# The second layer as two chains of two batches, half a layer apart, with other load and gate orders ahead of it

## The chip, the cores and the metric

The kernel runs on one core of a Trainium2 chip. The time is the device time of one execution in microseconds (us); before the change the median of three runs is 1864.62 us (1864.16 to 1864.63). Smaller is better.

## The reference

Four batches of 256 tokens of 512 values (1024 tokens, 8 tiles of 128) go through two layers, all in 32-bit floats.

Layer 0 adds to the hidden states a gated feed-forward block (RMS norm, 28 passes over 14 tiles of 128 hidden values for two halves of the tokens) and a Mamba2 block (projection, short convolution, chunked scan, gated norm, output product). The second layer, cut to what matters:

```python
h = x @ Win.T + bin                       # 512 -> 64 values for each token
for layer in range(4):
    y = silu(layernorm(h))                # over the 64 values
    y = sconv(y)                          # a recurrence over 256 tokens, done with cos/sin tables and two scans
    h = h + y * sc_lin
    y = silu(layernorm(h) @ W1.T + b1)    # 64 -> 256
    h = h + y @ W2.T + b2                 # 256 -> 64
out = layernorm(h) @ Wout.T + bout        # 64 -> 512
```

Beside it a linear product, `x @ (W * mask).T` (512 to 512), is taken of the same normalized tokens, and both are added to the running total.

## The kernel before

**Order.** Each engine has one hand-written queue: SP issues all DMAs, PE is TensorE, DVE VectorE, ACT ScalarE, POOL GpSimd. Semaphores tie the queues. Three stretches follow one another: the feed-forward block (28 passes of `up_gate(n)` and `down(n)`), the Mamba2 block (16 rounds of `double`, each of 10 steps q, the first two of which handle the two state projections), and the second layer.

**The feed-forward block.** For pass n PE runs `up_gate(n)` (24 matmuls, L1321) and `down(n-1)` (12 matmuls, L1332). The weights of pass n are loaded by `ffn_loads(n)` on SP (gate and up, L230, then down, L235), rounded by ACT (L562) and split by DVE (`low_gate_up`, L910). SP's queue ahead of pass 16 holds a wait for the last of 15 links of the step sizes' chain (L262, DVE L973 and L974), and two stores of their sums (`cs_rows`, L262 and L263). At pass 14 DVE also adds the first half's result to the total (`ffn_half(0)`, L933), which `down(14)` on PE waits for; in DVE's queue it stands behind `low_gate_up(16)`.

**The first round of the Mamba2 block.** PE runs projection 0, `down(27)`, bias transposes, gate 0, projection 1, gate 1, projection 2. Gate 1 (L1360) writes the PSUM bank of gate 0, and so waits for DVE's `gate(0)` (L1044), which needs ACT's `gate_tanh(0)` (L684). ACT's queue has that behind `decay` of chunks 0 and half of 1 (L678), the latter of which waits for a DMA of decay rows and POOL's masking (L372).

**The second layer.** The 64 values of h lie on the partitions, 64 for one half of the tokens and 64 for the other; `s` (0 or 1) chooses the batch within the half, so a 128x256 tile holds batches s and 2+s. Every step runs for s = 0 and then s = 1. `hs` in SBUF holds h. The steps: normalize tokens (`normalize2`, L1163), transpose (`xn2_transposes`, L1489), copy (L783), `enter` (L1498) makes h, DVE adds the bias. A norm is `center` (PE, L1526: h times I minus mean), squares and a copy (ACT, L796 and L798), `variances` (PE, L1532), plus eps (DVE, L1206), power (POOL, L541), `spreads` (PE, L1541), and a product (DVE, L1210). After the first norm of a layer come a tanh and an affine copy (ACT, L804 and L805), then DVE's chain L1238, L1242, two scans for each s (L1246), L1249, L1252 and L1255, which adds to `hs`. After the second norm come `up` (PE, L1561), activations on ACT (L815, L817) and DVE (L1227), products (DVE, L1223), `down_l1` (PE, L1568) and DVE's addition to `hs` (L1268). The linear product (`linear`, L1547, four matmuls of 512 columns for each token tile) is put between these steps, two tiles a layer in two PSUM banks; DVE adds it (L1214). At the end `output` (L1606) makes eight tiles, DVE adds each to the total (L1273) and SP stores it (L332).

Of the kernel before, what the change touches and what calls it, by code (L numbers as in the profile page):

```python
# [11 lines left out]
ALU = mybir.AluOpType  # L12
# [31 lines left out]
OUT_BANKS = [4, 5, 6, 7, 0, 2, 4, 5]  # L44
OUT_TILES = [4 * half + 2 * s + blk for s in range(2) for blk in range(2) for half in range(2)]
# [8 lines left out]
def program(nc, hid, in_wT, conv_par, norm_par, out_wT, dt_bias, neg_a, d_row, ln_w,  # L54
# [3 lines left out]
    with ctx:  # L58
# [15 lines left out]
        def at(name, offset, shape, dt=F32):  # L74
# [33 lines left out]
        hpar = sb("hpar", [128, 2])  # L108
        lpar_all = sb("lpar_all", [128, DEPTH, 12])
# [12 lines left out]
            "geo_step trig_step trig_stored lin_loaded w_loaded trig_loaded l1_masked cmat_ready half_ready rstd1_ready ln2T_done ln2T_copied h0_done h0_ready hc_done hcs_done sqr_done var_done ve_done rs_ready spread_done n_done v_done tz_done z_done xc_done scan_done y1_done y3_done h_done hb_done lin_done lin_added bias_added up_done fv_done hv_done ht_done hh_done dn_done h2_done r_ready b1_mm b1_added b1_ready w1_scaled bt_mm bt_ready wout_scaled out_done out_ready "  # L122
# [16 lines left out]
        x_loaded = [sem(f"x_loaded{n}") for n in range(3)]  # L139
        block = ctx.enter_context(nc.Block())  # L140
# [27 lines left out]
        win = at("win", WX_HI + 10240, [KT, DIM])[:]  # L168
# [3 lines left out]
        w2_all = at("w2_all", WX_LO + 4096, [DEPTH, 128])[:]  # L172
        wout = at("wout", WX_LO + 6144, [HID])[:]
        bout_row = at("bout_row", WX_LO + 8192, [HID])[0:1, :]
        hs, hb, hsq, hn, htz, hv = (at(n, WG_HI + 2048 * k, [2, SEQ])[:] for k, n in enumerate("hs hb hsq hn htz hv".split()))
        hx, hu = at("hx", WG_HI + 12288, [2, 2, SEQ])[:], at("hu", WG_LO + 8192, [2, 2, SEQ])[:]
        xn2_t = [at(f"xn2_t{n}", WG_LO + 2048 * n, [HID])[:] for n in range(4)]
# [6 lines left out]
        UP = ((4, 6), (2, 0))  # L184
        DOWN = 4, 3
# [12 lines left out]
        def _(sp):  # L198
# [60 lines left out]
            ffn_pairs(5, 8)  # L259
            sp.wait_ge(S["dt_dve"], DT_LINKS)  # L260
# [3 lines left out]
            for n in range(8, FT):  # L264
                for slot in range(2):
                    ffn_loads(2 * n + slot, slot)
                if n >= 9:
                    load_x(0, 2 * (n - 9))
                    load_x(0, 2 * (n - 9) + 1)
                    load_g(0, n - 9)  # L270
# [9 lines left out]
            def load_tail(t):  # L280
# [4 lines left out]
                elif t == 5:  # L285
                    sp.dma_start(lin_mask[:], lin_maskT.rearrange("(k p) n -> p k n", p=128)).then_inc(S["lin_loaded"], 16)
                    for dst, src in ((w1_all[:], w1T), (w2_all[:], w2T), (wout[:], wout_T), (bout_row, bout)):
                        sp.dma_start(dst, src).then_inc(S["w_loaded"], 16)
# [40 lines left out]
            sp.dma_start(trig[:], trig_d).then_inc(S["trig_loaded"], 16)  # L329
            for i, j in enumerate(OUT_TILES):  # L330
                sp.wait_ge(S["out_ready"], i + 1)
                sp.dma_start(out[j * 128:(j + 1) * 128, :], total[:, j, :]).then_inc(S["out_stored"], 16)  # L332
# [4 lines left out]
        def _(pool):  # L337
# [196 lines left out]

            power_rows(4, 6, 2)
            power_rows(6, 8, 3)

            def power(n):
                for s in range(2):
                    pool.wait_ge(S["ve_done"], 2 * n + s + 1)  # L540
                    nc.gpsimd.tensor_tensor(lstat[:, 2 + s, :], lstat[:, s, :], minus_half.to_broadcast([128, 4]), ALU.pow).then_inc(S["rs_ready"], 1)  # L541

            for l in range(DEPTH):
                power(2 * l)
                power(2 * l + 1)
                if l == 0:
                    pool.wait_ge(S["bt_ready"], 1)
                for j in (2 * l, 2 * l + 1):
                    pool.wait_ge(S["lin_added"], j + 1)
# [5 lines left out]
        def _(act):  # L555
# [229 lines left out]
            for j in range(4):  # L785
                copy_xn2T(j)
# [880 lines left out]
```

## Time and profile before

| | |
|---|---|
| median of three runs | 1864.62 us |
| the profiled execution, its time | 1866.79 us |
| its span, first to last instruction | 1865.0 us |
| mean granted TensorE clock | 0.986 |
| PE busy | 1807.4 us, 97% |
| DVE busy | 1350.3 us, 72% |
| ACT busy | 1164.1 us, 62% |
| POOL busy | 767.0 us, 41% |

The profile is of one execution. Its clock figure is the share of TensorE's full speed that was granted: 1.0 is 2.4 GHz and 0.5 is 1.2 GHz, and a figure between them is a mean over a stretch that holds both. The views used are the page, the chain that ended last (in order of time), the timeline of all engines, tables of busy time by stretch, and groups of instructions by line and shape. On PE each product of 32-bit floats shows as two matmul instructions, so one matmul of the code has x2 in a row. A row of the timeline gives the start, the length from first start to last end, the engine, the line, the operation and the count, and in brackets the idle time before it.

### The profile page before, as it was taken

The page shows a single profiled execution, that of the slowest core. Times are in us where ns is not written, and L with a number is a line of the kernel's source. Part 1 is how long each engine was busy: PE and PEld are TensorE (multiplying, and loading weights), DVE is VectorE, ACT ScalarE, POOL GpSimd, SP SyncE. Part 2 cuts the span into 40 slices and gives each one's busy share as a digit, 9 for nine tenths or more (in the row PEclk, how much of TensorE's full clock was granted, in tenths as well). Part 3 has the DMA queues.
Part 4 walks back from the last instruction along what each step waited for, and adds up shares of the span by engine and source line. Part 5 has one row for each costly group of instructions (what it writes and reads, how often), then busy time and mean ns, then how long its engine had stood idle before and what let it go on. Part 6 is the DMA issues. An engine that isn't in the chain of part 4 may idle for free.

```text
span 1865.0 us, 26595 instructions
## 1 busy us (share of the span) xinstructions
PE 1807.4 (97%) x9448; PEld 1406.5 (75%) x9448; DVE 1350.3 (72%) x1871; ACT 1164.1 (62%) x2410; POOL 767.0 (41%) x692
## 2 busy tenths in 40 slices
PE   6998997999999999999999999999999999999887
PEld 5787886787777777777877777777777777777544
DVE  6475446787778786978697768777877787778555
ACT  3352445677676766776686768676866676756333
POOL 4511232356335623562464346433733463323221
PEclk9999999999999999999999999999999999999988
DMA  4233442344234423442343234333532452333001
GB/s 139 72 120 96 142 143 82 119 127 151 71 132 138 147 69 130 130 142 79 114 157 114 86 125 154 100 108 118 159 96 91 142 160 73 113 109 117 5 1 46
DMA packets 172645, 206.01 MB, mean 110 GB/s; under 512 B 11617, under 2 KB 116449, under 8 KB 172386
## 3 DMA queue, kind: packets, MB, share of 16 engines
q1 hardware_dynamic: 172514, 204.32, 35.0%
q8 instruction: 76, 1.25, 0.3%
q14 instruction: 55, 0.45, 0.1%
HBM read 200.35 MB, written 3.93 MB: 110 GB/s over the span
## 4 chain that ended last, share of the span: by engine, by line
PE 91%; DVE 4%; ACT 1%; DMA 1%; issue 1%; POOL 0%; SPq 0%; POOLq 0%; DVEq 0%; ACTq 0%
PE PS L1350 24%; PE PS L1360 18%; PE PS L1406 18%; PE PS L1393 10%; PE PS L1321 8%; PE PS L1332 4%; PE PS L1371 3%; PE PS L1381 1%; DMA xb_raw<-up_wT_in 1%; PE PS L1526 1%; PE PS L1417 1%; PE PS L1561 1%; DVE hu L1246 1%; PE PS L1541 1%; DVE acc L1025 1%
## 5 line engine op out<-in xcount | busy, mean ns | idle before, releaser
L1025 DVE SCALAR_TENSOR_TENSOR acc<-PS,par_all,acc 128x510 f32<-128x510 f32 (+2 forms) x480 | 356.1, 742 | 197.6 <-ACT acc L658 193.2
L678 ACT ACTIVATE E<-csb,bias_t 128x256 f32<-128x256 f32 (+1 forms) x1024 | 381.3, 449 | 84.9 <-PE PS L1393 81.9
L345 POOL TENSOR_TENSOR wo_lo<-wo_raw,wo_hi 128x512 fp32r<-128x512 f32 x128 | 164.8, 1287 | 488.7 <-ACT wo_hi L702 488.7
L1040 DVE TENSOR_TENSOR E<-E,cbm 128x768 f32<-128x768 f32 x256 | 295.7, 1165 | 0.0
L1350 PE MATMUL PS<-xn_hi,wx_hi 128*128 128x512 f32 x640 | 265.5, 415 | 3.3 <-DVE acc L1025 3.3
L1350 PE MATMUL PS<-xn_lo,wx_hi 128*128 128x512 f32 x640 | 250.7, 392 | 0.0
L1350 PE MATMUL PS<-xn_hi,wx_lo 128*128 128x512 f32 x640 | 249.8, 390 | 0.0
L363 POOL TENSOR_TENSOR sqsum<-sqsum,sq 128x512 f32<-128x512 f32 x112 | 150.8, 1347 | 180.0 <-ACT sq L697 180.0
L1360 PE MATMUL PS<-xn_hi,wg_hi 128*128 128x512 f32 x512 | 211.1, 412 | 6.3 <-DVE sg L1044 6.3
L1406 PE MATMUL PS<-wo_hi,yn_hi 128*128 128x512 f32 x512 | 202.7, 396 | 1.8 <-DVE yn_lo L1059 1.2
L1360 PE MATMUL PS<-xn_hi,wg_lo 128*128 128x512 f32 x512 | 200.9, 392 | 0.0
L1360 PE MATMUL PS<-xn_lo,wg_hi 128*128 128x512 f32 x512 | 199.8, 390 | 0.0
L1406 PE MATMUL PS<-wo_hi,yn_lo 128*128 128x512 f32 x512 | 199.6, 390 | 0.0
L1406 PE MATMUL PS<-wo_lo,yn_hi 128*128 128x512 f32 x512 | 199.3, 389 | 0.0
L1393 PE MATMUL PS<-E,xT 128*64 128x256 f32 (+1 forms) x2048 | 196.1, 333 | 1.3 <-ACT xT L669 0.9
L664 ACT ACTIVATE thc<-acc 128x512 f32<-128x512 f32 x160 | 100.9, 631 | 153.3 <-DVE acc L1025 153.3
L658 ACT ACTIVATE acc<-PS,par_all 128x512 f32<-128x512 f32 x160 | 124.5, 778 | 113.6 <-PE PS L1350 113.6
L1393 PEld LDWEIGHTS PS<-E,xT 128*64 128x64 f32 x2048 | 126.5, 136 | 85.0 <-issue 44.7
L345 POOL TENSOR_TENSOR wx_lo<-wx_raw,wx_hi 128x512 fp32r<-128x512 f32 x80 | 108.0, 1350 | 153.6 <-ACT wx_hi L600 153.6
L372 POOL TENSOR_SCALAR_AFFINE_SELECT csb<-csb 128x1024 f32<-128x1024 f32 x128 | 141.0, 1102 | 46.1 <-DMA csb<-cs_rows 44.9
L1049 DVE SCALAR_TENSOR_TENSOR PS<-xs,par_all,PS 128x512 f32<-128x512 f32 x128 | 96.2, 752 | 85.1 <-PE PS L1393 85.1
L1350 PEld LDWEIGHTS PS<-xn_hi,wx_hi 128*128 128x128 f32 x640 | 120.0, 187 | 46.3 <-issue 17.5
(172 smaller groups left out, 3353.4 us busy)
## 6 DMA issues: line engine op xcount, KB each, us to landing
csb<-cs_rows SPq DMA_DIRECT2D x128, 768.0 KB, 5.1
wo_raw<-out_wT_in SPq DMA_DIRECT2D x128, 256.0 KB, 2.7
wx_raw<-in_wT_in SPq DMA_DIRECT2D x80, 256.0 KB, 2.9
wg_raw<-in_wT_in SPq DMA_DIRECT2D x64, 256.0 KB, 2.9
xb_raw<-gate_wT_in SPq DMA_DIRECT2D x28, 256.0 KB, 3.0
xb_raw<-up_wT_in SPq DMA_DIRECT2D x28, 256.0 KB, 3.3
dw_raw<-down_wT_in SPq DMA_DIRECT2D x28, 256.0 KB, 2.6
out<-total SPq DMA_DIRECT2D x8, 256.0 KB, 2.3
```

The source lines that it names most:

```text
L345: nc.gpsimd.tensor_tensor(lo, value, hi.bitcast(F32), ALU.subtract).then_inc(done, 1)
L363: nc.gpsimd.tensor_tensor(sqsum[:], sqsum[:], sq[:], ALU.add).then_inc(S["sqs_done"], 1)
L372: nc.gpsimd.affine_select(own, own, [[0, 4], [0, 2], [1, 128]], ALU.is_ge, masked, base=0, channel_multiplier=-1).then_inc(S["cs_masked"], 1)
L658: nc.scalar.activation(acc[:, t % 2], by_batch(PS[:, BX, :]), ACT.Identity, bias=tap_par(d, t, 4), scale=tap_par(d, t, 3)).then_inc(S["id_ ...
L678: a = nc.scalar.activation(E[:, c % 2, b, h, ROWS[s]], csb[:, c % 2, h, b, ROWS[s]], ACT.Exp, bias=bias_t[:, 4 * (d % 2) + 2 * b + s, GH * ...
L1025: nc.vector.scalar_tensor_tensor(out=dst, in0=by_batch(PS[:, BX, :])[:, :, 0:SEQ - k], scalar=tap_par(d, t, 3 - k), in1=dst, op0=ALU.mult, ...
L1040: nc.vector.tensor_tensor(E[:, c % 2, b], E[:, c % 2, b], m, ALU.mult).then_inc(S["sc_done"], 1)
L1321: a = mm(PS[:, 4 + 2 * slot + u, :], xb[:, slot, hw, k, u * 128:(u + 1) * 128], (nx_hi, nx_lo)[hx][:, k, half * HALF:(half + 1) * HALF], s ...
L1350: a = mm(PS[:, BX, :], (wx_hi, wx_lo)[hw][:, t, k, :], (xn_hi, xn_lo)[hx][:, k, p * HALF:(p + 1) * HALF], start=k == 0 and n == 0, stop=k ...
L1360: a = mm(PS[:, BG, :], (wg_hi, wg_lo)[hw][:, c, k, :], (xn_hi, xn_lo)[hx][:, k, p * HALF:(p + 1) * HALF], start=k == 0 and n == 0, stop=k ...
L1393: a = mm(PS[rows, BY, b * SEQ + s * 128:(b + 1) * SEQ], xT[:, c % 2, 2 * b + s, rows], E[:, c % 2, b, h, ROWS[s]], start=s == 0, stop=s == ...
L1406: a = mm(PS[:, BO + j, :], (yn_hi, yn_lo)[hy][:, c % 2, j * 128:(j + 1) * 128], (wo_hi, wo_lo)[hw][:, c % 2, :], start=c == 0 and n == 0, ...
```

## The change

- **Loads.** SP issues the weight loads of passes 16 and 17 ahead of the wait for the step sizes and the two `cs_rows` stores.
- **First gate.** In the first round ACT's `gate_tanh(0)` stands right behind the biases, ahead of all `decay`; DVE's `gate(0)` stands behind the first `silu` instead of behind the second projection's taps.
- **Chains.** The second layer is cut into chain x = 0 (batches 0 and 1) and x = 1 (batches 2 and 3), each a 128x256 tile. Chain 1 runs half a layer behind chain 0: in stage t one chain does a norm and the scan half while the other does a norm and the feed-forward half.
- **Centred sum alone.** `Win`, `W2` and the biases are centred once (`center_columns`, four small sums on PE), so that h is kept with its mean taken off, in a PSUM bank of each chain (`ACC`). `center` goes; instead `carry` (identity times the saved copy) restarts the bank, and `phase` (centring matrix times sc_lin/2, two matmuls over `hx`) and `down_l1` accumulate on it. DVE's L1252, L1255, L1268, L1227 and ACT's L829 go.
- **Edges.** `normalize2(0)` to `(3)` move from behind `gated` into the last step of the last round; the transposes and copies of tiles 0 to 3 move between the last output products; the biases of the layer are made between these. `linear` has one bank (`LIN`) instead of two, and the pair of `UP` banks is shared by the chains. The outputs of chain 0 are made while chain 1 does its last half layer.

```diff
@@ SP
             ffn_pairs(5, 8)
+            ffn_loads(16, 0)
+            ffn_loads(17, 1)
             sp.wait_ge(S["dt_dve"], DT_LINKS)
...
-            for n in range(8, FT):
+            for n in range(9, FT):
@@ ACT, first round
                             biases()
+                            gate_tanh(d, 0)
+                        else:
+                            conv_tanh(d, 1)
                         decay(d, q, 0)
-                        if q == 1:
-                            gate_tanh(d, 0)
-                            conv_tanh(d, 1)
                         decay(d, q, 1)
@@ ACT, second layer
+            for t in range(1, 2 * DEPTH):
+                first = t % 2
+                square_l1(first, t - first)
+                square_l1(1 - first, t - 1 + first)
+                half_silu(first, (t - first) // 2)
+                hidden_act(1 - first, (t - 1 + first) // 2)
+            square_l1(0, 2 * DEPTH)
+            square_l1(1, 2 * DEPTH - 1)
+            hidden_act(1, DEPTH - 1)
+            square_l1(1, 2 * DEPTH)
@@ DVE, last step of the last round
+                    elif last and q == 9:
+                        for j in range(4):
+                            normalize2(j)
@@ DVE, second layer
+            for t in range(1, 2 * DEPTH):
+                p, m = t % 2, 1 - t % 2
+                var_eps(p, t - p)
+                var_eps(m, t - m)
+                add_linear(t - 1)
+                normed(p, t - p)
+                normed(m, t - m)
+                phase_z(p, (t - p) // 2)
+                phase_scans(p, (t - p) // 2)
+                hidden(m, (t - m) // 2, 0)
+                hidden(m, (t - m) // 2, 1)
+            var_eps(0, 2 * DEPTH)
+            var_eps(1, 2 * DEPTH - 1)
+            add_linear(TT - 1)
+            normed(0, 2 * DEPTH)
+            normed(1, 2 * DEPTH - 1)
+            add_output(0, 2)
+            hidden(1, DEPTH - 1, 0)
+            hidden(1, DEPTH - 1, 1)
+            add_output(2, 4)
+            var_eps(1, 2 * DEPTH)
+            normed(1, 2 * DEPTH)
+            add_output(4, TT)
@@ PE, second layer
+            x_transposes(e, CT - 1)
+            pe.wait_ge(S["sg_ready"], CT * PAIRS)
+            xn2_transposes(0)
+            xn2_transposes(1)
+            out_product(e, CT - 3)
+            within(e, CT - 1)
+            xn2_transposes(2)
+            xn2_transposes(3)
+            out_product(e, CT - 2)
...
+            out_product(e, CT - 1, range(2))
+            pe.wait_ge(S["b1_added"], 2)
+            square_sums(e, last=True)
+            out_product(e, CT - 1, range(2, 4))
...
+            for t in range(1, 2 * DEPTH):
+                p, m = t % 2, 1 - t % 2
+                variance(p, t - p)
+                variance(m, t - m)
+                linear(t - 1, (KT - 1,))
+                spread(p, t - p)
+                spread(m, t - m)
+                up(m, (t - m) // 2)
+                carry(m, t - m)
+                carry(p, t - p)
+                pe.wait_ge(S["lin_added"], t)
+                linear(t, range(KT - 1))
+                phase(p, (t - p) // 2)
+                down_l1(m, (t - m) // 2)
```

New on PE: `carry(x, n)` is one matmul of 256 columns with 128x128 weights, `phase(x, l)` two such. `variance(m)` waits, besides for its squares, for the other chain's `var_eps`, as both write one bank.

## Rows read from the trace of the kernel before

**Rows 1.** Busy time by stretch: us; PE, PEld, DVE, ACT, POOL (instructions); clock, DMA share, GB/s.
```profile
1740.00:1770.00 30.00, 26.17 (x130) 13.91 (x128) 15.95 (x33) 11.47 (x24) 6.42 (x6) 0.94 0.00 1
...
1797.00:1824.00 27.00, 22.54 (x108) 13.10 (x104) 15.51 (x33) 9.18 (x20) 6.44 (x6) 0.81 0.00 1
```
**Rows 2.** The chain that ended last (start, length, what): starts of first and last norm.
```profile
1744.97 1.27 PE PS L1526 x4
...
1850.36 1.23 PE PS L1526 x4
```
**Rows 3.** The timeline around feed-forward pass 16.
```profile
149.62 0.39 PE L1321 MATMUL PS<-nx_hi,xb 128*128 128x512 f32 x1
...
163.09 0.77 PE L1332 MATMUL PS<-dw_hi,h_hi 128*128 128x512 f32 x1 [4.93 <-DVE total L933]
```
**Rows 4.** The chain that ended last, same stretch, and one row of a steady round.
```profile
153.98 4.43 DMA xb_raw<-up_wT_in
...
163.09 5.46 PE PS L1332 x12
...
174.38 2.72 PE PS L1332 x12
...
321.20 2.95 PE PS L1350 x12
```
**Rows 5.** The timeline of the Mamba2 block's first round.
```profile
274.47 2.88 ACT L678 ACTIVATE E<-csb,bias_t 128x256 f32<-128x256 f32 x8
...
275.53 0.39 PE L1360 MATMUL PS<-xn_hi,wg_lo 128*128 128x512 f32 x1
...
278.68 0.78 ACT L658 ACTIVATE acc<-PS,par_all 128x512 f32<-128x512 f32 x1 [1.32 <-PE PS L1350]
279.49 2.31 DVE L1025 SCALAR_TENSOR_TENSOR acc<-PS,par_all,acc 128x510 f32<-128x510 f32 x3 [3.89 <-ACT acc L658]
...
284.10 0.62 ACT L664 ACTIVATE thc<-acc 128x512 f32<-128x512 f32 x1
...
284.97 0.79 PE L1360 MATMUL PS<-xn_hi,wg_hi 128*128 128x512 f32 x1 [6.33 <-DVE sg L1044]
...
295.66 0.50 PE L1350 MATMUL PS<-xn_hi,wx_hi 128*128 128x512 f32 x1 [1.91 <-DVE acc L1025]
```
**Rows 6.** The timeline of the third layer of four (layer 2).
```profile
1802.75 5.42 PE L1547 MATMUL PS<-lin_w,xn2T 128*128 128x512 f32 x12
...
1804.59 0.42 DVE L1238 SCALAR_TENSOR_TENSOR hv<-htz,hv 128x256 f32<-128x256 f32 x1 [0.56 <-ACT hv L805]
...
1809.91 0.75 DVE L1252 TENSOR_TENSOR hx<-hx 128x256 f32<-128x256 f32 x2
...
1811.11 2.07 PE L1526 MATMUL PS<-hs,cmat 128*128 128x256 f32 x4 [2.95 <-DVE hs L1255]
...
1821.69 1.88 DVE L1223 SCALAR_TENSOR_TENSOR ffh<-fft,ffv 128x512 f32<-128x512 f32 x3
```
**Rows 7.** The timeline of the last feed-forward half, the last norm and the outputs.
```profile
1843.76 2.68 PE L1561 MATMUL PS<-hn,w_all 64*128 64x256 f32 x16
...
1848.41 1.94 PE L1568 MATMUL PS<-ffh,w_all 128*64 128x256 f32 x12 [0.61 <-DVE ffh L1223]
...
1851.02 0.38 ACT L796 ACTIVATE hsq<-PS 128x256 f32<-128x256 f32 x1 [2.19 <-PE PS L1526]
...
1855.17 0.42 DVE L1210 TENSOR_TENSOR hn<-hn,PS 128x256 f32<-128x256 f32 x1 [0.56 <-PE PS L1541]
...
1858.40 3.68 DVE L1273 TENSOR_TENSOR total<-total,PS 128x512 f32<-128x512 f32 x6 [0.35 <-PE PS L1606]
```
**Rows 8.** The timeline of the way into the second layer.
```profile
1730.40 1.04 PE L1489 MATMUL PS<-ident,xn_t 128*128 128x128 f32 x8
...
1734.70 1.94 PE L1498 MATMUL PS<-xn2T,win 128*64 128x256 f32 x8
...
1752.36 1.12 PE L1585 MATMUL PS<-wout,blp 64*128 64x512 f32 x2
```

More of the change, by code:

```diff
@@ L1130, in double @@
                     silu(d, q)
+                    if q == 0 and not after_first:
+                        gate(d, 0)
                     if last and q in (5, 6):
@@ new lines, in carry, with phase @@
+            def carry(x, n):
+                pe.wait_ge(C[x]["n_done"], n + 1)
+                mm(PS[:, ACC[x], 0:SEQ], ident[:], hcs[:, x, :], start=True, stop=False, skip_group_check=True)
+            def phase(x, l):
+                pe.wait_ge(C[x]["phase_step"], 5 * l + 5)
+                pe.wait_ge(S["scaled"], DEPTH + l + 1)
+                for r in range(2):
+                    a = mm(PS[:, ACC[x], 0:SEQ], csc[:, l, :], hx[:, x, r, :], start=False, stop=r == 1, skip_group_check=True)
+                a.then_inc(C[x]["hc_done"], 1)
@@ new lines, in down_l1, with output @@
+            def down_l1(x, l):
+                for f in range(2):
+                    pe.wait_ge(C[x]["hh_done"], 2 * l + f + 1)
+                    for r in range(2):
+                        a = mm(PS[64 * r:64 * r + 64, ACC[x], 0:SEQ], w2_all[:, 2 * l + f, :], ffh[:, x, f, r * SEQ:(r + 1) * SEQ],
+                               start=False, stop=f == 1, skip_group_check=True)
+                a.then_inc(C[x]["hc_done"], 1)
+            def output(first, end):
+                for i in range(first, end):
+                    r, blk = OUT_TILES[i] // 2 % 2, OUT_TILES[i] % 2
+                    q = slice(64 * r, 64 * r + 64)
+                    if i in (2, 3):
+                        pe.wait_ge(S["out_ready"], i - 1)
+                    mm(PS[:, OUT_BANKS[i], :], hn[q, i // 4, blk * 128:(blk + 1) * 128], wout[q, :], start=True, stop=True).then_inc(S["out_done"], 1)
@@ new lines, in _ @@
+            square_sums(e, last=True)
+            out_product(e, CT - 1, range(2, 4))
+            pe.wait_ge(S["cen_step"], 3)
+            for blk in range(2):
+                pe.wait_ge(S["ln2T_copied"], 4)
+                enter(0, 0, blk)
+                a = enter(0, 1, blk)
+            a.then_inc(C[0]["hc_done"], 1)
+            pe.wait_ge(S["ms_ready"], PAIRS)
+            variance(0, 0)
+            pe.wait_ge(S["o_added"], 4 * e + 2)
+            pe.wait_ge(S["l1_masked"], 2)
+            linear(0, (0,))
@@ L1513, in _ @@
+            spread(0, 0)
             xn2_transposes(4)
+            linear(0, (1,))
             xn2_transposes(5)
-            enter(0, 1)
-            enter(1, 0)
+            for blk in range(2):
+                pe.wait_ge(S["ln2T_copied"], 5 + blk)
+                enter(1, 0, blk)
+            pe.wait_ge(S["o_added"], 4 * e + 3)
+            pe.wait_ge(S["trig_loaded"], 32)
+            mm(PS[:, UP[0], :], blp[0:64, 2:3].to_broadcast([64, 128]), wout[0:64, :], start=True, stop=False)
+            mm(PS[:, UP[0], :], ones_row[:], bout_row, start=False, stop=True).then_inc(S["bt_mm"], 1)
@@ new lines, in _ @@
+            variance(0, 2 * DEPTH)
+            variance(1, 2 * DEPTH - 1)
+            linear(TT - 1, (KT - 1,))
+            spread(0, 2 * DEPTH)
+            spread(1, 2 * DEPTH - 1)
+            up(1, DEPTH - 1)
+            carry(1, 2 * DEPTH - 1)
+            pe.wait_ge(S["bt_ready"], 2)
+            pe.wait_ge(S["lin_added"], TT)
+            pe.wait_ge(C[0]["n_done"], 2 * DEPTH + 1)
+            output(0, 2)
+            down_l1(1, DEPTH - 1)
+            output(2, 4)
+            variance(1, 2 * DEPTH)
@@ L1610 @@
+            spread(1, 2 * DEPTH)
+            pe.wait_ge(C[1]["n_done"], 2 * DEPTH + 1)
+            output(4, TT)
 def kernel(**inputs):
```

460 lines of the change are left out of this document (190 added, 270 removed).

## The prediction

> **What bounds the kernel now.** I read the page first: PE is busy 97% of the span, so up to the second layer only places where PE stands still or is at the lower clock can pay. The table of stretches and the chain that ended last show three. One is at 158 to 163 us, where PE waits 4.93 us for DVE's L933 and then runs twelve matmuls in 5.46 us that elsewhere take 2.72 [rows 3, 4]. The next is at 278.6 to 285 us, where it waits 6.33 us for the first gate [rows 5]. The third is the second layer. Between the first norm's start (1744.97) and the last one's (1850.36) lie 105.4 us for four layers, 26.35 a layer [rows 2]. In layer 2 PE is busy 22.54 of 27 us at clock 0.81, DVE only 15.51, ACT 9.18 [rows 1]: no engine is full, one long dependence through all of them sets the time, both s in step. The low clock is 1.2 GHz for stretches that follow an idle PE: after 2.95 us without work the two centring products take 2.07 us, where the same at the last norm take 1.23 [rows 2, 6]. Layer 0, with less idle time, has 0.94 [rows 1].
>
> **Part A, loads of passes 16 and 17.** PE's idle 4.93 us comes from the load of pass 16, issued at 153.98 behind the wait and the stores, and landed 4.43 us later at 158.41; from there ACT's rounding, DVE's split and L933 take 4.68 us to PE's start at 163.09 [rows 3, 4]. What SP needs for pass 16 is `up_gate(14)`, whose last matmul ends at 150.01 [rows 3]. So the second of its DMAs goes out at about 150.5; at 3.3 us to land (the page's DMA table) it is there at 153.8, and PE can start at 158.5 instead of 163.09. PE itself is free at 158.16, so 0.3 us of idle remain. That is 4.6 us, and with no long idle time the twelve matmuls take 2.72 rather than 5.46: 2.7 more. **A = 7.3 us less**, between 3.5 (landing still 4.43, low clock stays) and 8. The stores now go out behind `down(14)`, near 161. Nobody waits for them before pass 18 on ACT, two passes of 8 us later, and their cover is ample. Past 163 PE has no wait up to 270, so the gain is kept.
>
> **Part B, the first gate.** Gate 0 ends at 275.92 [rows 5]. With `gate_tanh(0)` behind the biases it runs to 276.5, DVE's `gate(0)` to 277.2, and gate 1 starts when PE gets there (278.6, the idle time's start), with no wait. What is late next: the eight `decay` now run from 276.5 for 2.88 us, so ACT's first tap of projection 1 starts at 279.35 instead of 278.68; with 0.78 and DVE's taps of 2.31 the bank is free at 282.5 [rows 5]. PE waits 1.3 us there. Then tanh 0.62, four and four `decay` 2.88, tap 0.78 and taps 2.31 bring projection 3 to 282.5 + 6.6 = 289.1, where it started at 295.66 [rows 5]. **B = 6.5 us less** (5 to 7). The DMA of decay chunk 2 goes out 2 us later (behind chunk 0's `decay`); it is needed two steps on, 10 us later, which hides it.
>
> **Part C, the way in.** Before, the last output product ends at 1730.40 [rows 8]. DVE's four `normalize2`, at 0.63 us each (the spacing of its 512-wide products) [rows 6], now stand ahead of the `y_sum` that feeds the last output products, 2.5 us, and `center_columns`, two passes over 768 values (0.95 each by the same spacing) and a small one, adds 2.1 ahead of the last. PE's queue gets four transposes (1.04 us for two tiles) and 26 narrow instructions for the bias sums, 0.13 each like the transposes', 3.4 us, less the idle time now filled. I take +4.5 us: products end at 1734.9. Then `enter` of chain 0, as many columns as two rows of 1.94 [rows 8], to 1738.8; squares up to the spread of the first norm 3.2, to 1742.0. PE's queue behind it, mostly full: four transposes 2.1, two linear parts 1.8 (5.42/6 each, [rows 6]), four quarters of `enter` 3.9, two wide bias products 2.1 [rows 8], `carry` 0.45, less 0.3 for starts that overlap. Stage 1 starts at **1752**. Chain 0's scan half is done by then; it needs only its `phase`.
>
> **Part C, a stage.** Counted from the first square. A pair of norms takes 4.57 us in the last norm (1851.02 to 1855.59) [rows 7]; one linear part fits in the power's time. Behind it PE's queue at full clock: `up` 0.9 (2.68 for both s less 1.77 at mixed clock; half of the columns run side by side), two `carry` 0.9, three linear parts 2.7, `phase` 0.9, `down` 0.85 (12 instructions in 1.94, the first eight held by DVE) [rows 6, 7]. That is 6.25, and 10.8 in all. Beside it DVE: the first chain is normalized 0.9 earlier, at 3.7; tanh and copy 1.15; L1238 to L1249 for one chain (5.32 from 1804.59 to 1809.91 for two, with 0.42 not halved) 2.9 and 0.2 for waits that had the other s between them: the scans are ready at 8.0 [rows 6]. PE is behind its linear parts until 9.1. The two products of the other chain are ready at 9.4, before PE is through `phase` at 10.0. So **PE's order, not DVE, ends the stage**, by 0.6. For handoffs I add 0.2: **11.0 us a stage**, 22 a layer against 26.35, bounded by 10.4 (nothing lost) and 13.3 (half a layer of before). The clock stays at 2.4 GHz: no idle time on PE in a stage is over 0.6 by this order.
>
> One row speaks against it. The projection behind matmuls with 64-column weights takes 2.95 us where twelve others take 2.72, 0.23 more [rows 4]. The Trainium skill, TensorEngine Tiling (Array Packing), Key Properties, says that "changing tiling mode (not just tile) drains the TensorE"; the row agrees. By that rule the switches around `up` and ahead of `down` add some 0.5 us a stage. My sum has 0.2 for them, as half of them fall beside waits.
>
> **Part C, the end.** Seven stages, 77 us, bring the start of stage 8 to 1829. There the path is norms 4.6, `up` and a `carry` 1.4, chain 0's first two outputs 1.2, then on DVE two adds 1.3 and two products 1.3, `down` 0.6: 10.4. The next two outputs and their adds stand ahead of the last norm: 2.2. From its `var_eps` to its product 2.5. From there eight outputs took 1855.59 to 1862.08, 6.5 us [rows 7]; four fewer adds of 0.62 leave 4.0. The store took 2.9 to the span's end. Sum 22.0, with 0.4 for the clock after idle: 22.4. End: 1752 + 77 + 22.4 = 1851.4 against 1865.0: **C = 13.6 us less**.
>
> **Sum.** 7.3 + 6.5 + 13.6 = 27.4. The profiled execution took 1866.79 us, 1.8 over its span, and becomes 1839.4. The median lies 2.2 lower: 1864.62 - 27.4 = **1837 us**.
>
> **The rivals.**
> - *The chains run one behind the other.* The stage is a ring of four engines, and each in-order queue waits for both chains. If handoffs make a stage as long as half a layer of before, 13.3 with some low clock, seven cost 16 more: 1853. For it: a quarter of PE's stage is short instructions between waits. Against it: DVE has 6.2 us of work in 11, ACT less. 13%.
> - *A or B is not paid.* If the pass-16 load lands as late as before, or the round is held by decay rows or POOL's masking, 4 to 7 of the 13.8 are lost: 1841 to 1844. The stalls name other waits in the trace, so this is small: 12%.
> - *The low clock takes the stages.* This is the one that ends slower. PE's 6.25 us behind the norms become 12.5 at 1.2 GHz, so a stage is 17.3 and seven add 44: 1881. It decides from 4.4 of 7 stages at the low clock. The rows show the clock falling after 2.95 us idle, and staying up in layer 0 with less [rows 1, 6]; the new order has no such gap. 4%.
> - *A better tail.* A stage of 10.4 and a way in 2 us shorter: 1831. 11%.
>
> **How the numbers follow.** The forecast, 1833 to 1841, has 60%. The range 1829 to 1851 takes in the better tail, the unpaid stalls and most of a partly serial tail, and leaves out its far end and the low clock. Within 0.2% (3.7 us), about what a measurement of this kernel can tell from no change, would need 24 us of losses in just that size: 1%. Slower 4%, faster 95%.
>
> **What would show it.** A: no idle time over 1 us ahead of `down(14)`, and its twelve matmuls in about 2.7 us. B: gate 1 at once behind projection 1, projection 2 some 7 us earlier. C: stage 1's first square near 1738 (1752 less 13.8), stages of 11 us at a clock over 0.95, PE and not DVE as releaser at each stage's end, the last store some 2.9 us before the end. Wrong if PE idles over 1 us in a stage, if the products of the last round end much later than 4.5 us late, or if a stage is over 12 us.

## The result and the profile after

The changed kernel takes 1859.43 us (median), where the kernel before takes 1864.17 in the same comparison: a ratio of 0.9972 [0.9965, 0.9979], 0.28% faster. Forecast were 1837 us and a range of 1829 to 1851. The sign is as forecast, but only about a sixth of the gain came, and the time lies outside the range. One of its 17 executions took 2682.73 us at a mean clock of 0.636; the ratio leaves it out, and the median hardly moves by it. The profiled execution took 1859.36 us over a span of 1857.6, 7.4 less than the span before, at a mean granted clock of 0.985.

From the page of the kernel after, the span, the busy times, and the rows of the 40 slices for PE and its clock:

```profile
span 1857.6 us, 26732 instructions
...
PE 1815.4 (98%) x9518; PEld 1415.0 (76%) x9518; DVE 1339.4 (72%) x1841; ACT 1170.4 (63%) x2414; POOL 767.7 (41%) x692
...
PE   7999999999999999999999999999999999999887
...
PEclk9999999999999999999999999999999999999977
```

PE is busy for 8 us more than before in a shorter span, and the clock of the last two slices, 93 us, is in the sevens.

**The loads (A).** Pieces of the chain that ended last, kernel after, 149 to 166 us (start, length, what), which answer to [rows 3, 4]:

```profile
149.16 3.29 DMA xb_raw<-up_wT_in
154.79 2.21 DVE total L940
157.14 2.98 PE PS L1345 x12
160.12 5.44 PE PS L1334 x24
```

The DMA goes out 4.8 us earlier (1.3 of them because all of this execution stands that much earlier) and lands in 3.29 us; `down(14)` (now L1345) starts at 157.14 and takes 2.98 where it took 5.46. The 24 matmuls behind it end at 165.56, before at 174.38.

**The first gate (B).** From the timeline of the kernel after, the first matmul of projection 2, and from its chain projection 3 and a later one; they answer to [rows 5]:

```profile
273.64 0.50 PE L1363 MATMUL PS<-xn_hi,wx_hi 128*128 128x512 f32 x1 [1.10 <-DVE acc L1032]
...
280.10 4.62 PE PS L1363 x12
...
305.92 1.13 PE PS L1363 x4
```

Gate 1 follows projection 1 at once (at 269.66). Projection 2 starts at 273.64 after a wait of 1.10 us, projection 3 at 280.10 and at the low clock, and the group of projections that began at 321.20 [rows 4] begins at 305.92. So 15.3 us are gained by then, and they are kept up to the last round.

**The second layer (C).** Busy time of each engine by stretch, kernel after, one row for each of stages 2 to 7, one for a part of stage 3, and two for the end (stretch, length, busy us and instructions of PE, PE's weight loads, DVE, ACT and POOL, granted clock, DMA share, GB/s), answers to [rows 1]:

```profile
1751.50:1763.00 11.50, 9.99 (x56) 5.88 (x56) 6.24 (x12) 4.91 (x10) 3.27 (x3) 1.00 0.01 1
1763.00:1777.20 14.20, 12.71 (x56) 7.66 (x56) 6.26 (x12) 4.91 (x10) 3.26 (x3) 0.76 0.00 0
1766.00:1768.00 2.00, 2.00 (x17) 1.57 (x16) 1.11 (x2) 0.03 (x1) 1.28 (x2) 0.50 0.00 0
1777.20:1790.20 13.00, 11.45 (x56) 6.71 (x56) 6.26 (x12) 4.91 (x10) 3.26 (x3) 0.87 0.01 2
1790.20:1804.40 14.20, 12.71 (x56) 7.73 (x56) 6.26 (x12) 4.91 (x10) 3.26 (x3) 0.76 0.00 1
1804.40:1817.40 13.00, 11.45 (x56) 6.61 (x56) 6.26 (x12) 4.91 (x10) 3.27 (x3) 0.87 0.00 1
1817.40:1831.60 14.20, 12.71 (x56) 7.81 (x56) 6.26 (x12) 4.91 (x10) 3.27 (x3) 0.76 0.00 0
1831.60:1843.90 12.30, 8.82 (x50) 4.64 (x51) 4.34 (x9) 3.81 (x8) 3.27 (x3) 0.86 0.11 43
1843.90:1857.60 13.70, 7.54 (x24) 3.05 (x24) 4.35 (x8) 0.84 (x2) 1.02 (x1) 0.63 0.31 116
```

The same 56 matmul instructions take PE 9.99 us in one stage and 12.71 in the next. DVE, ACT and POOL have the same busy time in every stage. Inside stage 3 the clock is at 0.50, that is 1.2 GHz. Nothing but PE's clock tells a stage of 11.5 us from one of 14.2.

The chain that ended last, kernel after, in stage 2 (clock 1.00) and then in stage 3 (0.76), from the first square on, with short pieces left out:

```profile
1751.53 0.48 ACT hsq L786
1753.58 0.96 PE PS L1508 x2
1754.55 1.21 PE PS L1525 x16
1755.85 0.43 DVE hn L1196
1756.32 1.14 PE PS L1546 x8
1757.46 1.06 PE PS L1530 x4
1758.52 2.58 PE PS L1508 x6
1761.09 0.86 PE PS L1536 x4
1761.95 1.04 PE PS L1553 x8
...
1765.08 1.27 PE PS L1508 x2
1766.34 1.93 PE PS L1525 x16
1768.84 2.08 PE PS L1546 x8
1770.92 1.83 PE PS L1530 x4
1772.74 2.58 PE PS L1508 x6
```

The lines are `variance` L1516, `linear` L1508, `spread` L1525, `up` L1546, `carry` L1530, `phase` L1536, `down_l1` L1553. From `spread` to `carry` the low stretch takes PE 5.84 us against 3.41; the three linear parts behind it are at 2.58 again. What PE waits for in the second layer (for whom, us in total, times, the longest):

```profile
PE PS L1546 <- DVE hn L1196: 4.7, 8, 0.6
PE PS L1516 <- ACT hsq L786: 4.0, 7, 0.6
PE PS L1516 <- DVE lstat L1191: 2.8, 8, 0.3
```

So there is no idle time over 0.6 us in a stage, as the order was forecast to give, and the clock falls all the same. (The end has longer ones, up to 2.0 us.) In the row of before that the prediction read, the fall followed 2.95 us of idle time [rows 6].

**The account.** The first squares of the stages stand at 1739.82, 1751.53, 1763.02, 1777.24, 1790.21, 1804.44, 1817.41 and 1831.64 us. With the 15.2 us that A, B and an earlier start gave by the last round, stage 1 starts 3.0 us later than forecast (1739.82 + 15.2 = 1755.0 against 1752). The seven stages take 91.8 us instead of 77. The end takes 26.0 (1831.64 to 1857.6) instead of 22.4. Together part C misses by 3.0 + 14.8 + 3.6 = 21.4 us: forecast at 13.6 less, it is 7.8 more.

### The profile page after: what moved, and what is told of

Read it like the earlier page. It is cut to its first block, busy times and chain, and to the rows that moved or that the text cites. A ratio compares the mean times of both kernels' runs of the same rounds, so it can differ in the third digit from the quotient of the medians.

```text
span 1857.6 us, 26732 instructions
## 1 busy us (share of the span) xinstructions
PE 1815.4 (98%) x9518; PEld 1415.0 (76%) x9518; DVE 1339.4 (72%) x1841; ACT 1170.4 (63%) x2414; POOL 767.7 (41%) x692
## 4 chain that ended last, share of the span: by engine, by line
PE 93%; DVE 4%; ACT 1%; issue 1%; DMA 0%; SPq 0%; POOL 0%; DVEq 0%; POOLq 0%; ACTq 0%
PE PS L1363 24%; PE PS L1373 18%; PE PS L1419 18%; PE PS L1406 9%; PE PS L1334 8%; PE PS L1345 4%; PE PS L1384 3%; PE PS L1508 2%; PE PS L1394 1%; DVE acc L1032 1%; PE PS L1525 1%; PE PS L1430 1%; PE PS L1546 1%; PE PS L1530 1%; PE PS L1516 1%
```

## The experiments

Ratios are to the kernel before, from runs of the same chip, with 95% intervals.

### e1_loads_gate_only: parts A and B alone

The diff is against the kernel before; DVE's `gate(0)` moves with ACT's. Here and below, parts of a diff are left out.

```diff
+            ffn_loads(16, 0)
+            ffn_loads(17, 1)
             sp.wait_ge(S["dt_dve"], DT_LINKS)
...
                             biases()
+                            gate_tanh(d, 0)
+                        else:
+                            conv_tanh(d, 1)
                         decay(d, q, 0)
-                        if q == 1:
-                            gate_tanh(d, 0)
-                            conv_tanh(d, 1)
```

> The kernel before with only the two early edits: the loads of passes 16 and 17 ahead of the stores, and the first gate ahead of the decays. The second layer is the old one. In the changed kernel's trace the last round of the Mamba2 block comes 15.2 us earlier (the row at 1706.3 before is at 1691.1), of which 1.3 us lie ahead of both edits, and the span is only 7.4 us shorter. Theory one, the edits pay in full and the new second layer costs more than the old one: this kernel runs 13 to 15 us faster than before, ratio 0.992 to 0.993, and beats the changed kernel by 8 to 10 us. Rival, the 15.2 us are partly drift of the start and would be given back where the last weights or DVE's work wait: a gain of 5 to 8 us, ratio 0.996 to 0.997, no better than the changed kernel.

Measured: 1851.90 us, 0.9928 [0.9912, 0.9945], 13.0 less than the kernel before beside it. The two steps were forecast at 13.8. A kernel without the chains is faster than the changed one, by some 8 us.

### e2_chains_only: part C alone

The diff is against the changed kernel; ACT's and DVE's gate 0 go back to their old places too.

```diff
-            ffn_loads(16, 0)
-            ffn_loads(17, 1)
             sp.wait_ge(S["dt_dve"], DT_LINKS)
...
                             biases()
-                            gate_tanh(d, 0)
-                        else:
-                            conv_tanh(d, 1)
                         decay(d, q, 0)
+                        if q == 1:
+                            gate_tanh(d, 0)
+                            conv_tanh(d, 1)
```

> The changed kernel with the two early edits undone, so the old order of loads and the old first gate, with the new second layer of two chains. Theory one: slower than before by 8 to 10 us, ratio 1.004 to 1.005, as the chains lose what the edits win. The prediction on record had the chains 13.6 us faster, which would be ratio 0.993. Rival, that the new second layer is level with the old one and the edits are worth only 5: within 2 us of before.

Measured: 1871.03 us, 1.0035 [1.0022, 1.0048], 6.1 more than the kernel before. The chains by themselves make the kernel slower. What they cost and what A and B give add up (0.35 - 0.72 = -0.37%) to the whole change (-0.28%) within the intervals, so no hindrance between the parts shows, and nearly all of the miss is in part C (A and B fell 0.8 us short).

### e3_warm_chains: PE's waits filled

The changed kernel with matmuls that nobody reads, put where PE waits.

```diff
+            def warm(*columns):
+                for n in columns:
+                    mm(PS[:, UP[0], SEQ:SEQ + n], ident[:], xn2T[:, 0, 0:n], start=True, stop=True, skip_group_check=True)
...
+                warm(256)
                 variance(p, t - p)
+                warm(128)
                 variance(m, t - m)
                 linear(t - 1, (KT - 1,))
                 spread(p, t - p)
                 spread(m, t - m)
+                warm(256)
                 up(m, (t - m) // 2)
...
+            warm(256)
             variance(0, 2 * DEPTH)
+            warm(128)
             variance(1, 2 * DEPTH - 1)
```

> The changed kernel with three added matmuls in each stage whose results nobody reads (256, 128 and 256 columns, ahead of the first chain's variance, the second chain's variance and up), into unused columns of a free PSUM bank, in places where PE waits 0.6, 0.35 and 0.6 us. Theory one, the low granted clock in the norms (0.76 and 0.87 in stages 3 to 7, 14.2 and 13.0 us a stage, where the two at full clock take 11.5) comes from how little the array streams there: the clock rises to over 0.95 in the stages, they take 11.5 to 11.8, and the kernel is 8 to 12 us faster than the changed one, ratio to before 0.991 to 0.993. Rival, the clock does not depend on so small an addition: stages stay at 13 to 14.2 or get longer by up to 1.1, ratio 0.997 to 1.001.

Measured: 1847.35 us, 0.9903 [0.9887, 0.992]. More work on the fullest engine, and 12 us less than the changed kernel. In the profiled execution (1844.10 us, the fastest of four) stages 2 to 7 take 11.49 us each; the first takes 12.14, 0.4 more than in the changed kernel, as the added matmuls lengthen it. Busy time by stretch, one stage and the last 12.3 us:

```profile
1761.60:1773.10 11.50, 11.48 (x63) 6.71 (x64) 6.24 (x12) 4.91 (x10) 3.27 (x3) 1.00 0.00 0
1830.00:1842.30 12.30, 5.78 (x24) 2.13 (x24) 4.35 (x8) 0.81 (x2) 1.02 (x1) 0.85 0.34 128
```

The clock is 1.00 throughout the stages of this execution; the mean clocks of the other three, 0.993 to 0.996 against 0.998, show that they spent more time at the lower clock somewhere. Even the way in differs, ahead of the first added matmul. The chain of the changed kernel there (last output products and the square sums between them), and then that of this one:

```profile
1716.64 1.62 PE PS L1419 x6
1718.25 1.50 PE PS L1430 x8
1719.75 2.77 PE PS L1419 x6
```

```profile
1717.17 1.48 PE PS L1419 x6
1718.64 0.79 PE PS L1430 x8
1719.43 1.52 PE PS L1419 x6
```

The queues are the same up to here, so these 2.1 us are the clock's in one execution and not in the other. The spans differ by 15.3 us (1857.6 and 1842.3). That is 11.2 in stages 3 to 7 (68.6 against 5 x 11.49), 2.7 in the end (26.0 against 23.2), and 1.4 up to the start of stage 3 (1763.02 against 1761.62). The end is not all at full clock here either: its last eight outputs take 3.64 us, in e8 below 1.99.

### e4_warm_lockstep: the same cure for the old order

e1 with six matmuls of 256 columns in each layer's 2.95 us wait.

```diff
                 linear(j + 1, range(KT))
+                warm(*[256] * 6)
                 center(2 * l + 1, "h_done", 2 * l + 1)
```

> The first kernel of this call (old second layer with the two early edits) with six added matmuls of 256 columns a layer whose results nobody reads, after the linear product, where PE stands idle 2.95 us while DVE scans. Theory one, the low clock that follows this idle time (the two centring products 2.07 us instead of 1.13, the spreads 2.10 instead of 1.4, up 3.79 instead of 2.7) goes: 3 us a layer in three layers, 9 us faster than the kernel without them, ratio to before 0.987 to 0.989. Rival, the stretch of the norm itself draws the clock down: within 2 us of the kernel without them, or slower by the time by which the added work outlasts the gap.

Measured: 1849.37 us, 0.9913 [0.9895, 0.993], 2.5 less than e1 where 9 were expected, and with overlapping intervals. The rows of two layers of this kernel, and one of e1, from one layer's start to the next:

```profile
1757.96:1782.34 24.38, 20.96 (x117) 12.23 (x117) 15.49 (x32) 9.15 (x20) 6.46 (x6) 1.00 0.00 1
1782.34:1807.64 25.30, 22.52 (x117) 13.19 (x117) 15.48 (x32) 9.20 (x20) 6.45 (x6) 0.93 0.00 1
```

```profile
1755.86:1781.99 26.13, 21.02 (x105) 12.08 (x105) 15.49 (x32) 9.20 (x20) 6.44 (x6) 0.87 0.00 1
```

The first layer, where PE waited only a little, became longer: 27.54 us (from 1730.42 to 1757.96) against e1's 25.13 (from 1730.73 to 1755.86), as the added matmuls stand in the way there. That takes back 2.4 us. Filling one wait did not hold the clock in all layers, and where it held (24.38 us), the layer was only 1.7 us shorter than at 0.87: when both s go in step, much of the low stretch lies beside other engines' work. These 24.4 us are what the chains should be measured against. At full clock they take 2 x 11.49 = 23.0 a layer, 1.4 less, not 4.4. For four layers that is 5.6 us, out of which the longer way in and the extra half layer have to be paid. The two kernels with added matmuls, e3 and e4, are 2.0 us apart, with overlapping intervals: no gain of the chains is shown beyond the noise once the clock is helped in both.

### e5_loads_only: part A alone

The diff is against the kernel before.

```diff
+            ffn_loads(16, 0)
+            ffn_loads(17, 1)
             sp.wait_ge(S["dt_dve"], DT_LINKS)
```

> The kernel before with the reordered loads of passes 16 and 17 alone. The changed kernel's trace gives this part 7.5 us (PE's pass 16 ends 8.8 us earlier, 1.3 of it from the start), the record's sum 7.3: ratio to before 0.996, 6 to 9 us faster. The two early edits together gave 13.1, so the first gate's part is 5.5 to 6.5. Rival, the loads only move the wait: a gain under 3 us and all of the 13 from the gate.

Measured: 1859.21 us, 0.9972 [0.9962, 0.9982], 6.0 less; the interval is 3.4 to 7.1 us. That leaves about 7 of e1's 13 to the gate.

### e6_linear_in_gaps: the waits filled with work that is there

The changed kernel with no matmul added. Two of the three linear parts that stood together behind the carries go into the waits of the next stage's norm.

```diff
+                if t > 1:
+                    linear(t - 1, (1,))
                 variance(p, t - p)
+                if t > 1:
+                    linear(t - 1, (2,))
                 variance(m, t - m)
                 linear(t - 1, (KT - 1,))
...
-                linear(t, range(KT - 1))
+                linear(t, (0,))
                 phase(p, (t - p) // 2)
...
```

> The changed kernel with the three linear parts of a stage spread out: one ahead of the first variance, one between the two variances, where PE waits, and one still behind the carries; no work is added. Theory one (PE's queue ends the stage, and the low clock comes from how little it streams during the norms): with 1.1 us of waits filled a stage at full clock falls from 11.5 to 10.7 to 11.0, where DVE's scan chain takes over, and the clock in stages rises to 0.95 or more as it did with the added matmuls. The kernel is 14 to 17 us faster than the changed one, 1844 to 1847, level with or better than the one with added matmuls. Rival, a linear part ahead of the variance delays the norm by as much as it fills, and the stage stays at 11.5: 1847 to 1850. Rival two, the low clock comes back, as only added matmuls behind the spreads kept it up: 1852 or more.

Measured: 1847.07 us, 0.9911 [0.9889, 0.9933]. One stage and the end by stretch, and the waits of PE in the stages:

```profile
1761.20:1772.65 11.45, 9.98 (x57) 5.71 (x58) 6.24 (x12) 4.89 (x10) 3.29 (x3) 1.00 0.00 0
1818.50:1843.70 25.20, 16.25 (x76) 7.27 (x76) 8.67 (x17) 4.62 (x10) 4.30 (x4) 0.85 0.23 84
```

```profile
PE PS L1536 <- DVE hx L1210: 6.2, 7, 0.9
PE PS L1546 <- DVE hn L1196: 4.1, 7, 0.6
```

PE is busy for 9.98 of 11.45 us, as much as in the changed kernel's stage 2 (9.99 of 11.50), and waits up to 0.9 us for the scans. Yet the clock is 1.00 in all seven stages of this execution (1845.49 us; the four spread from 1843.12 to 1850.33, at mean clocks of 0.997 to 0.993), and the kernel gains as much as e3. So the amount of PE work in a stage does not decide by itself. What was altered is where the wide matmuls and the waits lie. Expected was a stage of 10.7 to 11.0 us. At full clock it is no shorter than in e3: the waits have gone from the norm to `phase`. By its chain, DVE's addition of the linear product, which now comes at the end of the norm (0.62 us at 1764.85), stands ahead of DVE's product `hn`, and from there DVE's scans set the time up to `phase`.

### e7_warm_short_linear: which engine ends a stage

e3, where PE's `linear` keeps one of its four parts for seven of the eight tiles. The output lacks those parts.

```diff
                 pe.wait_ge(S["lin_added"], t)
-                linear(t, range(KT - 1))
                 phase(p, (t - p) // 2)
```

> The kernel with the added matmuls, with three of the four parts of the linear product left out in seven of the eight token tiles (so those rows of the output lack most of that term). It tells whether PE's queue ends a stage of 11.5 us. Theory one, it does, and DVE's chain with the two products is 0.5 to 1.5 us behind it: the stage falls from 11.49 to 10.0 to 11.0 although 2.58 us of PE work are gone, and PE waits for DVE at phase. Rival, PE's order alone sets it: 8.9 us a stage. Rival two, the ring of handoffs sets it and the linear parts were hidden: 11.3 or more. The clock may fall again with less work on PE, which would blur it.

Measured: 1845.71 us, a single run beside 1865.19 of the kernel before; the stages are its result. They take 10.87 us at full clock (first squares at 1764.66, 1775.53 and 1786.41), against 11.49; one of them, from 1786.41 to 1798.90, is at 0.86 and takes 12.49. The waits of PE over two stages:

```profile
PE PS L1536 <- issue: 3.4, 2, 1.7
```

With 2.6 us taken from PE's queue only 0.6 come out, and PE waits 1.7 us ahead of `phase` (L1536). The view names no releaser, but `phase` needs DVE's product behind the scans, which ends at 1773.27, and starts at 1773.37. So the ring through DVE is 10.87, and PE's order ends the stage by 0.6.

### e8_gaps_and_end: the end as well

e6, with the end reordered on DVE and PE, and four added matmuls of 256 columns: one in each stage ahead of `up`, three around the last norm.

```diff
-            add_output(0, 2)
             hidden(1, DEPTH - 1, 0)
             hidden(1, DEPTH - 1, 1)
-            add_output(2, 4)
+            add_output(0, 2)
             var_eps(1, 2 * DEPTH)
+            add_output(2, 4)
...
                 spread(m, t - m)
+                warm(256)
                 up(m, (t - m) // 2)
...
             down_l1(1, DEPTH - 1)
-            output(2, 4)
+            warm(256)
             variance(1, 2 * DEPTH)
+            output(2, 4)
+            warm(256)
             spread(1, 2 * DEPTH)
+            warm(256)
             pe.wait_ge(C[1]["n_done"], 2 * DEPTH + 1)
```

> The kernel with the linear parts spread out, and the end changed: chain 1's last products on DVE ahead of the adds of chain 0's outputs, its last variance on PE ahead of outputs three and four, and four added matmuls of 256 columns whose results nobody reads (one a stage ahead of up, three around the last norm). In the changed kernel the stretch from stage 8's first square to the end of the span takes 26.0 us against 22.4 in the record's sum, at clock 0.86 and 0.63. Theory one: the last norm comes 1.4 us earlier by the products and 1.1 by the variance, and the outputs' eight instructions fall from 3.8 to about 2 us at full clock: 3 to 5 us faster than the kernel with spread linear parts alone. Rival, the adds and outputs only change places and the end gains under 1 us.

Measured: 1841.08 us, 0.9882 [0.9862, 0.9902], 6 less than e6, though the two intervals overlap. The seven stages take 79.8 us in both. The stretch from stage 8's first square to the end of the span is 20.4 us (1816.62 to 1837.0) at a clock of 1.00, in e6 25.2 at 0.85 and after the change 26.0 at 0.74. Order and added matmuls were altered together, so this run does not part them. In the changed kernel DVE's two products for the last half layer stand behind two adds that wait for outputs. The timeline there (idle time and its releaser in brackets):

```profile
1839.15 0.68 ACT L803 ACTIVATE ffv<-PS,b1p 128x512 f32<-128x512 f32 x1
...
1840.66 1.28 DVE L1225 TENSOR_TENSOR total<-total,PS 128x512 f32<-128x512 f32 x2 [2.91 <-PE PS L1563]
1841.86 1.29 DVE L1214 SCALAR_TENSOR_TENSOR ffh<-fft,ffv 128x512 f32<-128x512 f32 x2
```

DVE idles for 2.91 us. In the last 0.8 of it the first product could be made, as its input from ACT (L803) is there at 1839.83, but the adds stand ahead and wait for the outputs of PE. The product starts at 1841.86.

### e9_linear_ahead_of_up: all of it together

The changed kernel with the end of e8, the added matmuls ahead of both variances, and one linear part moved ahead of `up`, where PE waited 0.6 us for DVE.

```diff
+                warm(256)
                 variance(p, t - p)
+                warm(128)
                 variance(m, t - m)
                 linear(t - 1, (KT - 1,))
                 spread(p, t - p)
                 spread(m, t - m)
+                pe.wait_ge(S["lin_added"], t)
+                linear(t, (0,))
                 up(m, (t - m) // 2)
                 carry(m, t - m)
                 carry(p, t - p)
-                pe.wait_ge(S["lin_added"], t)
-                linear(t, range(KT - 1))
+                linear(t, range(1, KT - 1))
```

> The changed kernel with the new end of the run before, the added matmuls ahead of the two variances, and one linear part moved from behind the carries to ahead of up, where PE waits 0.6 us for a product of DVE. Theory one, from the ring times measured (PE's ring 11.49 us, DVE's 10.88): the stage falls to 10.9 to 11.1 at full clock, as the part fills the wait and puts up 0.3 later, which is off DVE's ring. Seven stages give 3 to 4 us: 1837 to 1839 as the median, ratio to before 0.985 to 0.987. Rival, the wait of the linear part for DVE's add of the tile before stands in PE's queue ahead of up and delays the stage: 11.4 or more, no gain on the 1841 of the run before.

Measured: 1839.60 us, 0.9869 [0.9854, 0.9884], faster than both kernels beside it, by 24 us and (e10) 18 us. A stage takes 11.03 us:

```profile
1760.80:1771.84 11.04, 11.02 (x61) 6.31 (x62) 6.24 (x12) 4.90 (x10) 3.26 (x3) 1.00 0.00 0
```

The wait ahead of `up` is filled with work that has to be done instead of an added matmul, and the stage is shorter by it, 0.46 us: a second sign, beside e7, that PE's queue is the limit. The end, ordered as in e8, takes 21.3 us at a clock of 0.87, where e6's took 25.2 at 0.85. So more than the clock was gained in the end, though the order alone was not run.

### e10_changed_again: the changed kernel once more

Nothing is altered, so there is no diff.

> The changed kernel as it is, beside the one above on the same chip, so that their difference is of one chip and one time. Both theories: 1857 to 1861, ratio to before 0.996 to 0.998, stages of 13.0 to 14.2 us with a granted clock under 0.9 and a mean over the span of 0.985 to 0.989.

Measured: 1858.06 us, 0.9972 [0.9961, 0.9984]. Its stages 2 to 7 take 11.49, 12.67, 14.35, 14.23, 12.95 and 14.22 us. Two of them by stretch:

```profile
1761.50:1774.17 12.67, 11.15 (x56) 6.59 (x56) 6.26 (x12) 4.90 (x11) 3.26 (x3) 0.87 0.00 0
1774.17:1788.52 14.35, 12.85 (x56) 7.60 (x56) 6.26 (x12) 4.90 (x10) 3.26 (x3) 0.76 0.01 2
```

Here stage 3 is at 0.87 and stage 4 at 0.76; in the other execution it is the other way round. The low stretches aren't tied to a stage. They fall as often, and cost 11.0 us in stages 3 to 7 (68.42 against 57.45).

## Why the prediction was wrong

**The failed step** is the sentence on part C's stage: "The clock stays at 2.4 GHz: no idle time on PE in a stage is over 0.6 by this order." Its second half holds (the longest is 0.6), and the first does not follow from it. I had read from the rows that the low clock follows a long idle time, since 2.95 us of it preceded the fall, and took the converse for granted. The runs showed in its place: stages at 0.76 and 0.87 with no wait over 0.6 us, 11.2 us lost in stages 3 to 7. With the waits filled by matmuls that nobody reads the clock in the stages is 1.00 and the span 15.3 us shorter (e3), and it is 1.00 too when work that is there is spread over the waits (e6). The rival "the low clock takes the stages", at 4%, had the mechanism at too high a dose. It had PE's 6.25 us double, 6.3 a stage, in all seven stages; five stages paid 1.5 or 2.7 each. It also looked at the stages alone, while in the end and on the way in there were low stretches too.

One more reading could have warned me. The prediction said that the clock stayed up in layer 0 of the kernel before. It was not at 1.00 there but at 0.94 [rows 1], and PE's longest wait in that stretch was 0.9 us. The Trainium skill, TensorE: Matmul & The Clock Gate, A second HAM failure mode, tells of a kernel in which PE idles briefly and often between groups of matmuls, and the clock swings between its two levels. The trace agrees, with the clock at 0.76 to 0.87 in stages whose longest wait is 0.6 us. The prediction didn't weigh that rule. That the waits are what draws the clock down is not shown, as e6 has waits too.

**The sizes that were off.**
- *A stage.* At full clock 11.49 us instead of 11.0. With the first one, 11.71, the seven would take 80.7 instead of 77: 3.7 us, and the clock's 11.2 make up the rest of the 14.8. From the first square to `up` it is 4.79 (forecast 4.57). Behind it `up` took 1.14 (0.9), the carries 1.06 (0.9), three linear parts 2.58 (2.7), `phase` 0.86 (0.9), `down_l1` 1.04 (0.85): 6.68 instead of 6.25. Together that is 0.65 more, of which 0.2 was allowed for. The prediction had put 0.5 a stage on mode switches from [rows 4] and counted 0.2 of it; `up` and `down_l1` take 0.43 us more than its sum. The Trainium skill, TensorEngine Tiling (Array Packing), Key Properties, states that changing the tiling mode drains TensorE. No run took the switches alone, so it is not shown that these 0.43 us are theirs.
- *The end.* 26.0 instead of 22.4. In e3 it is 23.2, with the last eight outputs still at the low clock: from their start to the end of the span it takes 7.4 us (1834.86 to 1842.3), e8 6.4 (1830.60 to 1837.0). So, as an estimate from these two, the end as ordered takes 22.2 at full clock, close to the 22.4 forecast, and the miss is the clock's. e8 reaches its last outputs 14.0 us after stage 8's first square, e3 15.8: its order and its added matmuls together give 1.8 more.
- *The way in.* 3.0 late. The last output products ended at 1722.52, 2.8 later than forecast (with the 15.2 us added, 1737.7 against 1734.9), of which 2.1 are the clock's by the comparison with e3.

Of e3's span, 1842.3, against the 1837.6 that the forecast means, the difference is 4.7: 4.1 for the seven stages (81.1 us, of which 0.4 are the added matmuls' in stage 1) and 0.8 for the end, while stage 1 starts 0.2 earlier than the 1738.2 forecast. So with the clock taken out the sum was short by some 4 us, and the stages are nearly all of it.

**What held.**
- *Part A.* Forecast 7.3. The end of the 24 matmuls is 8.8 us earlier, of which 1.3 are the execution's earlier start (PE's first instruction stands at 10.76, before at 12.07): 7.5. In time, 6.0 (e5). The landing, 3.3, and the release by DVE were as argued; the twelve matmuls took 2.98, not 2.72.
- *Part B.* Forecast 6.5. 15.3 - 8.8 = 6.45. In the prediction's times, which are 8.8 us later, projection 2 starts at 282.4 (forecast 282.5) after a wait of 1.1 (forecast 1.3), and projection 3 at 288.9 (forecast 289.1). That projection 3 then ran at the low clock, 4.62 us for twelve, was not forecast. A and B together took 13.0 us (e1), forecast 13.8.
- *PE and not DVE ends a stage, by 0.6.* In e7 the stage falls from 11.49 to 10.87 with PE out of the way, and the releaser at each stage's end in the changed kernel is PE's `down_l1`.
- *The other rivals.* The chains do not run one behind the other: a stage at full clock is 11.49 us, not 13.3. Where one waits for the other, at the shared bank of the variances, it costs PE 0.35 us a stage. A and B were paid.

**Where the expected gain of part C went.** 26.35 us a layer was the price of the old order with its low stretches. At full clock that order takes 24.4 (one layer of e4), the chains 23.0. Of the expected 4.35 a layer 2.0 were the clock's, counted as a gain of the chains, 1.0 was the stage forecast too short, and 1.4 are left. They then lost it again, and more: with PE on the path nearly all the time, a layer of two stages at 0.76 and 0.87 is 14.22 + 12.97 = 27.2 us, 4.2 over its full-clock length, where the old order lost 2.0 on the mean of its four layers (26.35 against 24.4).

**What stays open.** Why e6's order keeps the clock and the changed one, with the same PE work, does not. Both have short waits. e6 has one linear part ahead of the first variance, one between the variances and one behind the carries, but no run moved only one of them. Open too is whether e6's order keeps the clock in every execution: its four have mean clocks of 0.993 to 0.997, and only one was profiled. Also open is why e4 still had stretches at the lower clock in some layers; only one of its waits was filled.

## What to carry to other kernels

Take the clock out of a comparison of two orders first: read both at full clock, or fill the waits with matmuls that nobody reads, and only then count what the order itself gives (here 1.4 us a layer, not 4.4). That no wait is long doesn't mean that the clock stays up. In a ring of narrow matmuls with many short waits, try spreading the wide independent ones over the waits instead of running them in one block, which gave 12 us here. And when an engine becomes the path, whatever slows that engine is paid in full. Added matmuls belong only where the engine really waits: in e4's first layer they cost 2.4 us.

## What the hardware showed that I had not expected

- TensorE's clock fell to 1.2 GHz within stages whose longest idle time on PE was 0.6 us; the same 56 instructions took 9.99, 11.45 or 12.71 us. Which stages were struck differed between two executions of the same kernel.
- Adding 640 columns of unread matmuls a stage to an engine that was busy for 98% of the span made the kernel 12 us faster, by the clock.
- The same 9.98 us of PE work in a stage had the clock at 1.00 in one order (e6, 11.45 us) and at 0.76 to 0.87 in five of seven stages of another (13.0 to 14.2 us).
- The low clock can differ between two executions ahead of the place where the kernels differ: the square sums took 1.50 us in the changed kernel and 0.79 in e3.
